# In-place x1, a ring of ten gelu tiles, two output queues, idle products, and a Newton step for three variances

## The diff under test

The sums of the experts, of the convolution and of the chosen tokens are kept in x1 itself; x2 and x3 go. The freed memory gives a ring of ten gelu tiles (four before) and of five weighted tiles (three before). The outputs leave over the queues of SyncE and of ScalarE, one half each. The loads are shared out differently, and no gate rows are spread by TensorE any more (SPREAD 0). Stages `idle` are matrix products whose results nobody reads: 11 in four places of the start, beside 7 (8 before) ahead of everything. For chunks 1, 2 and 3 of the first norm the power of GpSimd is replaced by the stages `guess` and `newton`, whose code stood in the kernel before without being used. STAGES is a new order throughout: both images' first norms and nearly all second norms now come ahead of the first `up`; only its start and its end are shown. The edits of `resid`, `wadd`, `tc`, `conv_read` and `pick` that only put X1 for X2 or X3 are left out.

```diff
-SQ_RING, NT_RING, G_RING, TMP_RING = 2, 3, 4, 3
+SQ_RING, NT_RING, G_RING, TMP_RING = 2, 3, 10, 5
 BCW_RING = 2
-SPREAD = 2
+SPREAD = 0
+ACT_LOADS = [(1, 1), (1, 2), (1, 3)]
+LATE_TURN = 5
 GATE_ROWS = 32
-IDLE_FIRST = 8
+IDLE_FIRST = 7
...
-tc 1 0 @0; sq 1 0; vsum 1 0; rstd 1 0; tc 1 1 @1; tc 1 2 @2; tc 1 3 @3; sq 1 1; vsum 1 1; sq 1 2; tc 1 4 @4; mulT 1 0; vsum
-1 2; sq 1 3; rstd 1 1; rstd 1 2; mulT 1 1; back 1 0 @0; vsum 1 3; sq 1 4; evac 1 0; tc 1 5 @5; vsum 1 4; sq 1 5; mulT 1 2;
-back 1 2 @2; back 1 1 @0; rstd 1 3; tc 1 7 @1; evac 1 2; mulT 1 3; evac 1 1; back 1 3 @3; rstd 1 4; vsum 1 5; tc 1 6 @2;
-evac 1 3; sq 1 7; cfold 0 @3; mulT 1 4; sq 1 6; back 1 4 @4; csq 0; gcen @0; rstd 1 5; vsum 1 7; gcen_read; vsum 1 6; cz 0
-@3; rstd 1 7; cmax 0; mulT 1 5; cvec 0 @3; cneg 0; mulT 1 7; back 1 5 @5; cpow 0; cs 0; x1 0; back 1 7 @3; glog 0 @1; tc 2 0
-@0; x1 2; x1 1; rstd 1 6; evac 1 5; glog_rows 0; tc 2 2 @5; x1 3; glog_turn 0 @1; sq 2 0; sq 2 2; vsum 2 0; glog_read 0;
-mulT 1 6; rstd 2 0; evac 1 4; tc 2 1 @6; back 1 6 @1; vsum 2 2; gscale 0; mulT 2 0; tc 2 3 @2; gmax 0; sq 2 1; back 2 0 @0;
...
-fdown 1 @3; count 0 6 @6; evac 4 6; rstd 4 7; mulT 4 7; evac 4 4; back 4 7 @7; ffn 1; wmul 1; rlog 1 0 @2; wadd 1; resid 6;
-evac 4 7; rlog 1 1 @7; decide 0 6; rlog_read 1 0; rlog_read 1 1; wstore 1; select 0 7; count 0 7 @3; fup 5 1 @5; decide 0 7;
-wcast 1; fup 6 1 @2; select 1 0; resid 3; hits 0; fgelu 5 1; count 1 0 @7; decide 1 0; select 1 1; fup 5 0 @4; ranks 0 @1;
-resid 7; count 1 1 @7; ffn 3; decide 1 1; fgelu 5 0; fup 6 0 @6; select 1 2; count 1 2 @0; decide 1 2; fgelu 6 0; select 1
-3; fdown 5 @4; count 1 3 @0; mask 0; ffn 5; fup 4 1 @5; fgelu 6 1; decide 1 3; wmul 3; mspread 0 @4; select 1 4; columns 1
-@7; fgelu 4 1; count 1 4 @0; fup 4 0 @1; decide 1 4; mspread 1 @0; resid 5; select 1 5; mspread 2 @5; fgelu 4 0; count 1 5
-@6; fdown 6 @3; wadd 3; decide 1 5; select 1 6; columns_read 1; pick 2; count 1 6 @1; fdown 4 @2; wmul 5; decide 1 6; select
-1 7; count 1 7 @1; ffn 6; wadd 5; pick 0; resid 4; ffn 4; fup 7 0 @5; out 2; decide 1 7; fgelu 7 0; fup 7 1 @3; hits 1;
-mspread 3 @1; wmul 6; fgelu 7 1; wadd 6; ranks 1 @5; fdown 7 @4; pick 1; out 0; wmul 4; pick 3; out 1; wadd 4; ffn 7; mask
-1; mspread 6 @5; out 3; mspread 4 @1; mspread 5 @0; pick 6; pick 5; out 6; pick 4; out 5; out 4; mspread 7 @4; wmul 7; wadd
-7; pick 7; out 7
+tc 1 0 @0; sq 1 0; vsum 1 0; tc 1 1 @1; tc 1 2 @2; rstd 1 0; mulT 1 0; tc 1 3 @0; sq 1 1; sq 1 2; vsum 1 1; vsum 1 2; guess
+1 1; tc 1 4 @3; tc 1 5 @4; idle 0 1 @5; tc 1 6 @5; guess 1 2; sq 1 4; newton 1 1; newton 1 2; vsum 1 4; back 1 0 @6; sq 1 3;
+vsum 1 3; sq 1 6; guess 1 3; mulT 1 1; mulT 1 2; tc 1 7 @7; vsum 1 6; newton 1 3; back 1 1 @1; sq 1 7; rstd 1 4; back 1 2
+@2; mulT 1 3; evac 1 0; evac 1 2; sq 1 5; vsum 1 7; evac 1 1; rstd 1 6; mulT 1 4; idle 1 5 @6; back 1 3 @0; rstd 1 7; evac 1
+3; back 1 4 @1; vsum 1 5; cfold 0 @0; csq 0; mulT 1 7; mulT 1 6; cz 0 @0; cmax 0; rstd 1 5; evac 1 4; back 1 6 @5; cvec 0
+@0; back 1 7 @1; mulT 1 5; cneg 0; cpow 0; cs 0; gcen @7; evac 1 6; evac 1 7; back 1 5 @4; x1 0; evac 1 5; idle 2 3 @6;
+cfold 1 @6; gcen_read; x1 1; csq 1; tc 2 0 @7; x1 2; cz 1 @6; cmax 1; sq 2 0; vsum 2 0; rstd 2 0; tc 2 1 @4; cvec 1 @6; x1
+3; cneg 1; sq 2 1; tc 2 2 @5; cpow 1; vsum 2 1; glog 0 @6; glog 1 @1; sq 2 2; mulT 2 0; glog_rows 0; glog_turn 0 @0; cs 1;
+glog_read 0; back 2 0 @6; vsum 2 2; x1 4; x1 6; tc 2 3 @7; sq 2 3; gscale 0; x1 7; gmax 0; idle 3 2 @2; tc 2 7 @0; glog_rows
+1; sq 2 7; glog_turn 1 @1; tc 2 4 @3; tc 2 6 @2; vsum 2 3; gfirst 0; gexp 0; sq 2 4; x1 5; gsecond 0; rstd 2 1; rstd 2 2;
...
+@4; columns_read 0; ffn 3; back 4 4 @6; vsum 4 7; rstd 4 6; evac 4 4; mulT 4 5; back 4 5 @5; evac 4 5; rstd 4 7; mulT 4 6;
+back 4 6 @0; mulT 4 7; fup 0 1 @2; back 4 7 @5; wmul 3; evac 4 6; rlog 1 0 @0; evac 4 7; rlog 1 1 @5; fup 6 1 @6; wadd 3;
+ffn 2; rlog_read 1 1; decide 0 6; select 0 7; rlog_read 1 0; resid 4; select 1 0; fgelu 0 1; fup 5 0 @4; count 0 7 @0; count
+1 0 @1; fup 5 1 @2; resid 7; fgelu 6 1; fgelu 5 0; decide 1 0; decide 0 7; fup 0 0 @0; fup 6 0 @6; select 1 1; count 1 1 @4;
+fgelu 6 0; fgelu 0 0; hits 0; decide 1 1; wmul 2; select 1 2; fdown 1 @5; fgelu 5 1; count 1 2 @4; decide 1 2; fdown 0 @0;
+wstore 1; wadd 2; resid 6; wcast 1; select 1 3; ranks 0 @4; ffn 1; count 1 3 @5; ffn 0; fdown 5 @0; mask 0; mspread 2 @4;
+resid 5; decide 1 3; select 1 4; count 1 4 @5; wmul 1; decide 1 4; ffn 5; select 1 5; fup 4 0 @1; pick 2; wmul 5; wadd 5;
+fgelu 4 0; columns 1 @5; columns_read 1; count 1 5 @0; mspread 3 @3; wmul 0; decide 1 5; out 2 1; wadd 1; fup 7 1 @6; select
+1 6; fup 4 1 @1; pick 3; mspread 1 @0; fgelu 7 1; count 1 6 @5; decide 1 6; out 2 0; fdown 6 @4; fgelu 4 1; select 1 7; pick
+1; out 3 1; count 1 7 @1; decide 1 7; ffn 6; hits 1; wadd 0; fdown 4 @5; ranks 1 @4; wmul 6; mspread 0 @1; out 1 1; fup 7 0
+@2; mask 1; ffn 4; out 3 0; out 1 0; mspread 5 @0; mspread 4 @4; pick 0; fgelu 7 0; pick 5; wadd 6; wmul 4; mspread 6 @1;
+wadd 4; pick 6; out 0 1; out 0 0; out 5 1; out 5 0; out 6 0; fdown 7 @5; pick 4; ffn 7; wmul 7; mspread 7 @0; out 6 1; out 4
+1; wadd 7; pick 7; out 4 0; out 7 1; out 7 0
...
         b = BANK[s]
         mine = (b, b + 1) if s[0] in PAIRED else (b,)
         earlier[s] = list(dict.fromkeys(last[m] for m in mine if m in last))
+        if s[0] == "idle":
+            continue
         for m in mine:
             last[m] = s
         turn[s] = uses[b]
         XH1 = sb("norm1", [P, IMG * SIDE])
         X1 = sb("x1", [P, IMG * SIDE])
         XN2 = sb("norm2", [P, IMG * SIDE])
-        X2 = sb("x2", [P, IMG * SIDE])
-        X3 = sb("x3", [P, IMG * SIDE])
         XH4 = XH1
         FT = X0
         WB = XN2
         @block.sync
         def _(sp):

-            for k in range(QUARTERS):
-                sp.dma_start(chunk(X0, k)[HALF[0], :], in_dram(x, 0, k)).then_inc(s_x[k], 16)
-            sp.dma_start(K2[:, :], late).then_inc(s_late, 16)
-            for k in range(QUARTERS, CHUNKS):
+            for k in range(CHUNKS):
                 for i, h in enumerate(HALF):
-                    sp.dma_start(chunk(X0, k)[h, :], in_dram(x, i, k)).then_inc(s_x[k], 16)
+                    if (i, k) not in ACT_LOADS:
+                        sp.dma_start(chunk(X0, k)[h, :], in_dram(x, i, k)).then_inc(s_x[k], 16)
+                if k == LATE_TURN:
+                    sp.dma_start(K2[:, :], late).then_inc(s_late, 16)
             sp.dma_start(KW[:, :], weights).then_inc(s_weights, 16)
             sp.dma_start(KM[:, :], more).then_inc(s_more, 16)

                                      rows[0:len(big)].unsqueeze(0).to_broadcast([C, len(big), T])).then_inc(s_wide[im], 16)
                         sp.dma_start(chunk(WB, small)[h, :], rows[len(big):QUARTERS, 0:COLS[small]].to_broadcast([C, COLS[small]])).then_inc(
                             s_wide[im], 16)
-                elif name == "out":
-                    k, = piece
+                elif name == "out" and piece[1] == 0:
+                    k, i = piece
                     done(sp, "mspread", k)
-                    for i, h in enumerate(HALF):
-                        sp.dma_start(in_dram(out, i, k), chunk(X3, k)[h, :]).then_inc(s_out[k], 16)
+                    sp.dma_start(in_dram(out, i, k), chunk(X1, k)[HALF[i], :]).then_inc(s_out[k], 16)

             for k in range(CHUNKS):
                 sp.wait_ge(s_out[k], HALVES * 16)
                     k, e = piece
                     done(pool, "down", k, e)
                     need(pool, s_acc, place("acc", k, e - 1) + 1 if e else 0)
-                    pool.tensor_tensor(chunk(X2, k), chunk(X2 if e else X1, k), TMP[:, slot(TMP_RING, "mulw", k, e), 0:COLS[k]],
+                    pool.tensor_tensor(chunk(X1, k), chunk(X1, k), TMP[:, slot(TMP_RING, "mulw", k, e), 0:COLS[k]],
                                        ALU.add).then_inc(s_acc, 1)
...
         @block.scalar
         def _(act):
             act.dma_start(K1[:, :], early).then_inc(s_early, 16)
-            for k in range(QUARTERS):
-                act.dma_start(chunk(X0, k)[HALF[1], :], in_dram(x, 1, k)).then_inc(s_x[k], 16)
+            for i, k in ACT_LOADS:
+                act.dma_start(chunk(X0, k)[HALF[i], :], in_dram(x, i, k)).then_inc(s_x[k], 16)
             act.wait_ge(s_fill, 1)

             def table(func, n):
                     func, bias = (ACT.Gelu, col["b1e"]) if name == "gelu" else (ACT.Gelu_apprx_tanh, col["fb1"])
                     frees(act.activation(G[:, n % G_RING, :, 0:COLS[k]], PS[:, BANK[up]:BANK[up] + 2, 0:COLS[k]], func,
                                          bias=bias[:, e:e + 1]), *up)
+                elif name == "out" and piece[1] == 1:
+                    k, i = piece
+                    done(act, "mspread", k)
+                    act.dma_start(in_dram(out, i, k), chunk(X1, k)[HALF[i], :]).then_inc(s_out[k], 16)
                 elif name == "ffn":
                     k, = piece
                     full(act, "fdown", k)
...
```

(50 more changed lines are left out.)

36 lines of the change are left out of this document (25 added, 11 removed).

## The program it belongs to

```python
# x is (16, 64, 56, 56); tokens are pixels, 64 channels each
x = x + ln_c(x) * s(x)                 # s: sigmoid(relu(q) @ W.T), q from the normed image's channel means
t = tokens(x)
t = t + moe(ln_t(t))                   # 8 experts 64 -> 128 -> 64, gelu, top 2 by softmax of logits;
                                       # computed as sum over all e of cw[:, e] * (gelu(t @ W1[e] + b1[e]) @ W2[e] + b2[e])
x = image(t)
x = x + conv(ln_c(x))                  # four binarized 5-tap convolutions
t = tokens(x)
w = ln_t(t) @ wr + br                  # router: the 1567 tokens of an image with the largest w
t[chosen] += (gelu(ln(t) @ w1 + b1) @ w2 + b2) * w   # 64 -> 256 -> 64, tanh gelu
```

## Baseline

| | |
|---|---|
| median of 3 runs | 220.69 us (220.53 to 221.55) |
| profiled execution, its own time | 220.15 us |
| its span, slowest core | 218.4 us (cores: 213.5 to 218.4) |
| TensorE busy | 198.3 us, 91% of the span |
| VectorE busy | 160.5 us, 74% |
| GpSimd busy | 140.4 us, 64% |
| ScalarE busy | 127.1 us, 58% |
| chain that ended last | TensorE 63%, DMA 13%, VectorE 10% |

### Its profile

How to read it: one execution, slowest core, us unless ns; L and a number is a source line. 1 busy time by engine, 2 the same in 40 slices (tenths; PEclk the granted TensorE clock), 3 DMA queues, 4 the chain that set the end, 5 groups by cost and what they waited for, 6 DMA issues and landing times.

```text
span 218.4 us, 4372 instructions; the slowest of 8 cores (213.5 to 218.4 us)
## 1 busy us (share of the span) xinstructions
PE 198.3 (91%) x1378; PEld 106.9 (49%) x1378; DVE 160.5 (74%) x416; ACT 127.1 (58%) x217; POOL 140.4 (64%) x127
## 2 busy tenths in 40 slices
PE   5978999979999989989999999999999999799940
...
DVE  2287688989888999258666558698779978865960
...
PEclk9998599999999999999999999999999999958996
...
GB/s 107 260 229 3 0 3 3 108 21 25 182 249 235 166 53 145 112 230 206 87 68 201 30 101 72 0 87 0 0 9 144 3 0 3 36 118 0 54 105 139
...
## 3 DMA queue, kind: packets, MB, share of 16 engines
...
...
## 4 chain that ended last, share of the span: by engine, by line
PE 63%; DMA 13%; DVE 10%; SPq 4%; issue 3%; ACT 2%; POOL 1%; ACTq 0%; DVEq 0%
PE bank L814 17%; PE bank L822 13%; DMA weight_bcast<-cw_scratch 8%; PE bank L728 8%; PE bank L882 6%; PE bank L736 5%; PE bank L838 5%; SPq L500 4%; DMA cw_scratch<-cw_rows 3%; PE bank L866 2%; DMA x_in<-x 2%; DVE weighted L1074 2%; PE bank L726 2%; PE bank L850 1%; DVE norm_tok L969 1%
## 5 line engine op out<-in xcount | busy, mean ns | idle before, releaser
L548 POOL TENSOR_TENSOR x<-x,weighted 128x448 f32<-128x448 f32 (+1 forms) x64 | 65.0, 1030 | 28.5 <-DVE weighted L1074 26.1
L686 ACT ACTIVATE gelu<-bank,w_first 128x896 f32<-128x896 f32 (+1 forms) x64 | 56.3, 912 | 25.3 <-PE bank L814 17.1
L538 POOL TENSOR_TENSOR rstd<-var_sum,minus_half 112x8 f32<-112x8 f32 (+1 forms) x32 | 47.3, 1485 | 24.6 <-DVE var_sum L951 24.6
L814 PE MATMUL bank<-norm,w_first 64*128 64x448 f32 (+1 forms) x256 | 50.5, 515 | 1.3 <-DVE weighted L1074 1.1
L1074 DVE SCALAR_TENSOR_TENSOR weighted<-bank,w_first,weight_bcast 128x448 f32<-128x448 f32 (+1 forms) x64 | 38.2, 621 | 17.5 <-PE bank L822 10.3
L822 PE MATMUL bank<-gelu,w_more 128*64 128x448 f32 (+1 forms) x256 | 47.6, 502 | 2.6 <-DVE weighted L1074 2.6
L814 PEld LDWEIGHTS bank<-norm,w_first 64*128 64x128 f32 x256 | 21.9, 185 | 25.1 <-issue 23.7
L822 PEld LDWEIGHTS bank<-gelu,w_more 128*64 128x64 f32 x256 | 16.3, 136 | 28.0 <-issue 26.7
L951 DVE TENSOR_REDUCE var_sum<-square 112x8 f32<-112x520 f32 (+1 forms) x32 | 19.9, 623 | 12.2 <-ACT square L594 11.5
L594 ACT ACTIVATE square<-bank 112x512 f32<-112x512 f32 (+1 forms) x32 | 17.3, 545 | 16.6 <-PE bank L728 14.5
L969 DVE SCALAR_TENSOR_TENSOR norm_tok<-bank,rstd 112x512 f32<-112x512 f32 (+1 forms) x32 | 19.6, 619 | 2.8 <-POOL rstd L538 2.3
...
## 6 DMA issues: line engine op xcount, KB each, us to landing
...
```

Source lines behind the costliest of these rows:

```text
L538: pool.tensor_tensor(tokens(RS, layer, k), tokens(VS, layer, k), HALF_NEG[0:TL, 0:groups(k)], ALU.pow).then_inc(s_rs, 1)
L548: pool.tensor_tensor(chunk(X2, k), chunk(X2 if e else X1, k), TMP[:, slot(TMP_RING, "mulw", k, e), 0:COLS[k]], ALU.add).then_inc(s_acc, 1)
L686: frees(act.activation(G[:, n % G_RING, :, 0:COLS[k]], PS[:, BANK[up]:BANK[up] + 2, 0:COLS[k]], func, bias=bias[:, e:e + 1]), *up)
L814: last = pe.matmul(PS[:, BANK[stage] + i, 0:COLS[k]], w[h, e, :], chunk(src, k)[h, :], start=True, stop=True)
```

## Forecast, written ahead of the run

TensorE, busy 198.3 us of a span of 218.4, was taken to set the pace, with gains only at the two ends. The terms -2 -1 -2.9 -0.3 = -6.2 us gave about 214.5 us, between 209 and 220.

## On the chip

New time over old: 0.9924, so faster.

The kernel after takes 219.31 us (median of 5 runs, 219.13 to 219.46) beside 221.1 us for the kernel before in the same session: ratio 0.9924, 95% interval 0.9901 to 0.9946. That is 1.8 us, where 6.2 were forecast.

A forecast was written before the change was run, and what follows sets the result against it.

The forecast's parts named there:

- the three terms that were to carry it: Start: about 2 us from idle products and denser order, perhaps 1 from moved powers; end: about 2.9 from an earlier search.
- the second queue gives some 0.3 us: At the end of the kernel: storing outputs over a second queue saves some 0.3 us.
- the idle products and the denser order give back 2 of the 3.4 us that the low clock costs at the start: At the start: two 8 us windows at clock 0.76 and 0.81 cost about 3.4 us; about 2 come back.
- The rival that I named: At the start: norms ahead of the first expert give 10 us more low clock, about 223 us; slower by over 0.5%: 0.13.
- the threshold search starts 2.9 us earlier and the moved work fills its gaps: At the end, second image: fup and fdown work moved behind the last router product lets the search start about 2.9 us earlier.
- The low clock at the end is worth 2.9 us: After the last router product: TensorE works the second window at a clock of 0.64, worth 2.9 us.
- the Newton step takes about 1 us off: First norms at the start: moving three GpSimd powers to ScalarE takes perhaps 1 us off, against one more table load.
- Deeper rings move little: From about 96 to 184 us, where TensorE has no slack: deeper rings move little; no term in the sum.

## Review

### Why the prediction was right in its direction and wrong in its size

The main cause: the gain of 1.8 us comes, as far as the runs can tell, from the second output queue, which the forecast had at 0.3 us. With that queue as the only edit the kernel took 0.9852 of the time before (0.9772 to 0.9932), where the whole change took 0.9924 (0.9901 to 0.9946). The whole change with a single output queue took 0.9962 (0.9917 to 1.0007), which is told neither from no change nor from the whole change. The new order, which was to bring the gain, shows none that stands clear of chance: the old order in the new code, two queues included, took 0.9915 (0.9850 to 0.9981). So the direction came out right by luck, through the smallest term of the sum; the three terms that were to carry it gave nothing that the runs can tell, or lost time.

The steps below cut a core's time in three: up to its last router product (`rlog` of the second image), from there to the end of the last `pick`, and from there to the end of the span.

- **Step: the second queue gives some 0.3 us. This term was mis-sized.** From the end of the last pick to the end of the span the median core needed 6.5 us before, 3.9 with the second queue as the only edit, and 2.7 after the whole change; with the whole change but one queue it needed 3.7. So the queue is worth 2.6 us in the old order and 1.0 in the new one. Before, sixteen stores, 0.58 us of issue each in the median, stood on one queue; the last was issued at 215.9 us, 4.0 after the last pick had ended. The Trainium skill, in "DMA: Bandwidth & Descriptors", section "Issuing engines are not separate DMA queues", says that issuing from several engines saves only the issuing sequencer's time, usually small beside the transfer. The traces agree on what is saved: from issue to landing a store took 2.3 us in the median before, and 2.3 and 2.6 on the two queues after. At the end of this kernel the saved issue time is not small.

- **Step: the idle products and the denser order give back 2 of the 3.4 us that the low clock costs at the start. This failed.** Six of the eight cores fell to half clock between about 20 and 36 us. Cores 5 and 7 of one execution, with one program, had their first expert product at 38.46 and 44.30 us and the last router product at 179.39 and 185.20: 5.8 us, nearly all of it from the fall. The order by itself does need help there: without its 11 idle products all eight cores worked at 0.50 from 20 to 32 us and the kernel took 1.0074 of the time before (1.0030 to 1.0118). With 13 more, six cores kept the clock, and the time was 0.9868 (0.9766 to 0.9969) of before, since two cores that fell still set the end; but other executions with the 11 alone had two, four, four and six such cores, so what the 13 did is open. The rival that I named, a longer low clock because the norms stand ahead of the experts, is what happened at the start, while the clock at the end recovered. Of its premise only a part is so: all eight first norms stood ahead of the first expert product before, too, and of the second norms three are finished ahead of it in the new order (one before), though seven are begun.

- **Step: the threshold search starts 2.9 us earlier and the moved work fills its gaps. This failed as well.** The last router product stood at 184.5 us on the slowest core before and at 185.2 after (medians 183.8 and 183.6); on the fastest cores it stood at 180.3 and 179.4. From there to the last pick a core at full clock needs 24.5 us in the old order: two cores show that, one in each trace of the kernel with the second queue as the only edit. In the new order the eight cores needed 28.4 to 29.6, the slowest of them at full clock until 209 us. So the new order lengthened this stretch by 4 to 5 us. About 2 of them are the last products of chunk 7, which stand behind the ranks and masks, and for which GpSimd waits 3.62 us on the slowest core: with these products moved ahead the stretch is 27.2 us on all cores and the kernel took 0.9821 of the time before (0.9723 to 0.9919). The 2.7 us that are left are near the 2.9 of work that was moved behind the router product, as if it had been added and had filled no gap; no run shows that alone. I had counted the work that was moved and not looked at which stage now came last.

- **The low clock at the end is worth 2.9 us. This reading held.** In the old order the stretch from the last router product to the last pick took 24.5 us at full clock on those two cores. Before, it took 27.4 to 27.5 on four cores (granted clock 0.90 to 0.94 and 0.64 to 0.68 in the two windows of 8 us from 184 us on), and 26.1 to 26.2 on three whose clock fell about half as much (0.79 and 1.00, 0.95 and 0.83, 1.00 and 0.79). It went, too: 1.00 after, 0.64 before, between 192 and 200 us on the slowest core. The longer path of the step above took more than it gave back.

- **Step: the Newton step takes about 1 us off. Not shown.** With GpSimd's power put back the kernel took 0.9977 (0.9932 to 1.0023), not clear of the kernel after. A core that kept the clock had its third and fourth place of idle products at 22.77 and 30.31 us with the power and at 22.76 and 30.30 with the Newton step: there the step gives nothing.

- **Deeper rings move little** in the dense stretch. No run speaks against it: the second queue without them gave 0.9852, the queue with rings, in-place sums and the new sharing of the loads 0.9915, with intervals that overlap. They were not run alone.

In sum, of medians over the cores: -0.2 us before the last router product, +1.9 from there to the last pick (against the cores at full clock the clock gives back 2.9 and the order takes 4.8), and -3.8 from there to the end. Of the last, the queue is 2.6 us if it is added first and 1.0 if it is added last; the rest comes with the order, in which the last pick stands alone, 2.8 us behind the others, and most stores are out by then.
